# Attention with row maxima: where turned maxima and outputs pass, and how 72 items of row scores are dealt out

## The chip, the cores and the metric

One core of one Trainium2 chip runs the whole program. The metric is the device time of one execution in microseconds (us), lower is better. A core has five engines with a queue each: TensorE (PE in the profile, PEld for its weight loads), VectorE (DVE), ScalarE (ACT), GpSimd (POOL) and SyncE (SP), which here only issues transfers. They meet through semaphores. SBUF is the memory that all of them work on; PSUM is the small one that TensorE writes, in banks of 512 f32 columns by 128 partitions.

## What is computed

Two layers on x of shape (4, 2048, 256): each normalises x, runs an attention and a feed-forward gate on the result, and adds attention times silu(gate) to x. The second layer is the one that matters here:

```python
q, k, v = (x @ w + b for w, b in ((wq, bq), (wk, bk), (wv, bv)))   # 16 heads of 16
q, k = _apply_rope(q, k, sin, cos)
att = jnp.einsum('bhtd,bhsd->bhts', q, k) * scale
att = jnp.where(causal[None, None], att, -jnp.inf)
att = jax.nn.softmax(att, axis=-1)
y = jnp.einsum('bhts,bhsd->bhtd', att, v)
```

T is 2048. Its gate is a mixture of 8 experts, two per token, with places given out in order of the tokens; tokens are gathered and results scattered by a table.

## The kernel before

`layers_phase` does the first layer and the second layer's projections, `attend_phase` the second attention, `experts_phase` the experts, `combine_phase` the last sum. All of the change that moves work is in `attend_phase`.

**Two passes over the scores.** The attention runs over 16 groups (`NGROUPS`, 4 batches by 4 sets of `G` = 4 heads). The exponential needs each query's row maximum first. So every score is computed twice. *Row scores*, queries on the partitions, serve only for the maxima: TensorE writes them to `p1` (`NP1` = 2 buffers of two banks), and VectorE reduces them (L1850). *Key scores*, keys on the partitions, go to a ring of `NST` = 3 banks of `so`; the maximum has by then been put into two extra rows of the query operand `qs` as a high and a low f16 part, so ScalarE's exponential (L1812) takes the score less its maximum straight from PSUM to `ex`. The values' matmuls (L1755) multiply `ex` by `vs` into the fourth bank of `so`, called `ob`, one for a whole quarter.

**Order of work.** The 2048 queries are four quarters of 512 (`qc` 0 to 3). Causality gives 3, 7, 11 and 15 steps of key tiles to a quarter, `NS` = 36 steps with 4 heads each, so 144 exponentials a group; a step is two half-steps (two heads each), 72 in all, numbered 0 to 71. The last three steps of a quarter have masked key tiles, whose mask is added by small matmuls (L1645). TensorE's queue is written out by hand, half-step by half-step, in `half_step`: for either head the key scores, beside them (in the other half of the array's rows) the row scores of one item of a stream; then further items of that half-step alone; then, in `behind`, the values' matmuls of a step begun three half-steps ago. Quarters end with steps 2, 9, 20 and 35 (`ends`).

**The stream of row items.** A full group's stream `run` holds the items of its own quarter 3 and of the next group's quarters 0, 1 and 2 (`ahead` = 1): 30 + 6 + 14 + 22 = 72 items ("c") of up to 1024 columns for VectorE; masked ones are among them, and some are small (512) or come in two pieces (256 and 768). The first group's first three quarters are the *lead*, before the groups. Before the change `run` has eight more entries: four "t" and four "o". They pass through `p1` like an item, in its order:
- "t": the negated maxima `negmax` (L1856) of a quarter are transposed (L1704) two items after the quarter's last; VectorE writes the high part (L1863) and the low part (L1865) to `mT`, of which there is one; SyncE carries it into `qs` with eight small transfers (`maxima`, L1544), awaited by TensorE before the quarter's first key scores.
- "o": a quarter's output, copied from `ob` by ScalarE (`out_copy`, L1802), is transposed in four pieces (L1717); VectorE takes the reciprocal of the sums (L1836) and multiplies (L1839) into `yout`; SyncE writes it out (L1550). "o" stands four half-steps after the quarter's last step, for quarter 3 in the next group (`back` = 1). In the first group a dummy stands for that one.

The half-step of each entry comes from a balance of work:

```python
def slots(items):
    work = np.cumsum([sum(w + HW for _, _, _, w in x[4]) if x[0] == "c" else 2 * P for x in items])
    return [min(u for u in range(2 * NS) if step_work[u + 1] * work[-1] >= w * step_work[-1]) for w in work]
```

In a full group it puts two items into half-steps 14, 20, 31, 41 and 59, "t" into 2, 32, 38 and 52, "o" into 4, 10, 24 and 46, and no item into 2, 4, 19, 23 and 40; all others have one. `open_rows` waits (semaphore `mx`) until VectorE has finished the entry two places back; `open_keys` waits (`ex`) until ScalarE has taken the key scores three places back. The last group's stream (`tail`) has its own quarter 3 alone.

**GpSimd and SyncE.** GpSimd scatters the experts' table: 64 tiles, one after the other in a loop, two indirect transfers each (L1616 to L1621), and is then idle until it gathers the first tokens. SyncE's queue holds, for a group: maxima of quarter 2, the loads of two groups on, output 3 of the group before, outputs 0 and 1, maxima of quarter 3 and of the next group's 0, output 2, maxima of 1.

Of the kernel before, what the change touches and what calls it, by code (L numbers as in the profile page):

```python
# [19 lines left out]
ALU = mybir.AluOpType  # L20
# [10 lines left out]
P = 128  # L31
# [10 lines left out]
NT = T // P  # L42
# [1169 lines left out]
class FirstLoads:  # L1212


    def __init__(self, nc, ctx, io, dram):
        def sb(name, shape, dt=F32):
# [22 lines left out]
        self.sev = Events(nc, ctx, "es", dict(part=4, stat=2, sent=1, spread=1, scale=11), {"sent", "spread"},  # L1239
                          {"part", "stat", "sent", "spread", "scale"})  # L1240
        self.pev = Events(nc, ctx, "ew", dict(w0=2, w1=2, t0=1, t1=1, g0=TT, g1=TT, out0=TT, out1=TT),
                          {"w0", "w1", "t0", "t1", "g0", "g1", "out0", "out1"}, {"g0", "g1", "out0", "out1"})
        self.xev = Events(nc, ctx, "ex", dict(now=1, wh=4, wl=4, named=1), set())
# [25 lines left out]
    def part_size(self, dve, e, u, j, f):  # L1269
        w = (self.w1, self.w2)[j]  # L1270
        self.sev.done(dve.tensor_reduce(self.part_stat[:, u, j, f:f + 1], self.half_of(w, u, f), AX, ALU.max,
                                        apply_absolute_value=True), "part")

    def sizes(self, dve, e, u):
        self.sev.done(dve.tensor_reduce(self.stat[:, u, 1:2], self.b1[:, e:e + 1].rearrange("p o h -> p (o h)"), AX, ALU.max,
                                        apply_absolute_value=True), "stat")
        self.sev.wait(dve, "part", e, 4)
        self.sev.done(dve.tensor_reduce(self.stat[:, u, 0:3:2], self.part_stat[:, u], AX, ALU.max), "stat")

    def spread_sizes(self, sp, e, u):  # L1280
        self.sev.wait(sp, "stat", e, 2)
# [42 lines left out]
class LastLoads:  # L1324
# [7 lines left out]
    def __init__(self, nc, ctx, io, dram, soon):  # L1332
# [11 lines left out]
        names = {f"slot{k}" for k in range(self.SLOTS)}  # L1344
        self.into = Events(nc, ctx, "fi", dict.fromkeys(sorted(names), 2), names, names)
# [3 lines left out]
    def load(self, sp, n):  # L1349
        for name, dst in (("y", self.y), ("x1", self.x1)):  # L1350
            k = n % self.SLOTS
            src = self.dram[name][n * SEG:(n + 1) * SEG, :].rearrange("(t p) d -> p t d", p=P)
            self.into.done(sp.dma_start(dst[k], src), f"slot{k}")  # L1353
# [13 lines left out]
def attend_phase(nc, io, dram, keep, soon):  # L1367


    with ExitStack() as ctx:  # L1370
# [18 lines left out]
        mT = sb("mT", [QROWS, PART, P], F16)  # L1389
# [43 lines left out]
        def stream(quarters, turned):  # L1433
            out = []
            for (ahead, qc), t in zip(quarters, turned):
                chunks = quarter(ahead, qc)
                out += chunks[:2] + ([("t",) + t] if t else []) + chunks[2:]
            return out

        TURNED = 4
        turnings = [(2 * (ends[qc] + 1) + TURNED, 0, qc) for qc in range(SPB)]
        turnings = sorted((h - 2 * NS, 1, qc) if h >= 2 * NS else (h, back, qc) for h, back, qc in turnings)
# [4 lines left out]
        step_work = np.cumsum([0] + [steps[u // 2][1][-1][1] + steps[u // 2][1][-1][2] + 2 * P - HALF for u in range(2 * NS)])  # L1449

        def slots(items):
            work = np.cumsum([sum(w + HW for _, _, _, w in x[4]) if x[0] == "c" else 2 * P for x in items])
# [962 lines left out]
```

## Time and profile before

| | us |
|---|---|
| median of 3 runs (3125.85 to 3130.57) | 3129.96 |
| the profiled execution, its time | 3127.68 |
| its span, first to last instruction | 3125.9 |
| busy over the span: PE / DVE / ACT / POOL | 2827.6 / 2630.9 / 1919.0 / 663.6 |
| mean granted TensorE clock over the span | 0.974 of full |

Spans and busy times are of that one execution. The attention of layer 2 is the stretch from about 800 to 2285 us; the experts follow, and the last sum begins near 3000. In a row of busy time by window stand: the window, its length, then the busy us and the instructions of PE, PEld, DVE, ACT and POOL, the granted clock (1.00 is full), the mean busy share of the transfer engines and GB/s. In a timeline: start, length, engine and line, operation, what it writes <- what it reads, shape, how many in a row are merged, and in brackets the idle time before it and what ended that. In a list of groups: the same, with busy us and the mean ns of one behind the bar, then the idle time before them. PE's ends are modelled, so a busy PE is not one at its peak.

### The profile page before, as it was taken

The numbers are of one execution on the slowest core, as the hardware profiler recorded it, in microseconds if no ns is written. First come the engines' busy times: TensorE is split into PE (matmuls) and PEld (weight loads), VectorE is DVE, ScalarE is ACT, GpSimd is POOL, SyncE is SP. The second block draws the span as 40 slices with busy tenths as digits, with TensorE's granted clock in tenths as the row PEclk, the third lists the DMA queues.
The fourth block names the chain that finished last, engine by engine and source line by source line (L and its number), as shares of the span: only waits on it lengthen the run. The fifth ranks groups of instructions, "written<-read, shape, count | busy, mean of one in ns | idle before, by whom it ended". The sixth has DMA issues, their size and how long they took to land. (4 is left out here: it accounts for less than half of the span.)

```text
span 3125.9 us, 65727 instructions
## 1 busy us (share of the span) xinstructions
PE 2827.6 (90%) x26519; PEld 1517.1 (49%) x26520; DVE 2630.9 (84%) x3704; ACT 1919.0 (61%) x3446; POOL 663.6 (21%) x1035
## 2 busy tenths in 40 slices
PE   4888899882799999999999999999989999999987
PEld 3555555551243334333334333333356666666655
DVE  4888888876999999999999999999757787778667
ACT  2555555541388888888888888888844343433335
POOL 1343333342232222100000000000023333333300
PEclk9999999995699999999999999999999999999999
DMA  2233333326221323221122222110322221243247
GB/s 72 64 93 93 91 95 95 89 68 139 52 36 24 56 56 54 56 54 22 39 56 56 54 56 54 18 43 22 100 66 75 79 78 50 79 145 97 98 133 258
DMA packets 254883, 231.71 MB, mean 74 GB/s; under 512 B 62189, under 2 KB 237293, under 8 KB 254317
## 3 DMA queue, kind: packets, MB, share of 16 engines
q1 hardware_dynamic: 238200, 193.91, 24.5%
q0 software_dynamic: 16384, 33.64, 3.5%
q8 instruction: 210, 3.44, 0.5%
q14 instruction: 89, 0.72, 0.1%
HBM read 125.78 MB, written 101.07 MB: 73 GB/s over the span
## 5 line engine op out<-in xcount | busy, mean ns | idle before, releaser
L1812 ACT ACTIVATE at_ex<-at_so 128x512 f32<-128x512 f32 (+1 forms) x2304 | 1181.5, 576 | 331.0 <-PE at_so L1645 160.7
L1850 DVE TENSOR_REDUCE at_best<-at_p 128x2 f32<-128x1024 f32 (+3 forms) x1280 | 1280.9, 1058 | 95.5 <-PE at_p L1665 67.9
L1684 PE MATMUL at_so<-at_qs,at_ks 50*128 50x512 f16 (+3 forms) x2560 | 721.5, 351 | 11.7 <-ACT at_ex L1812 6.6
L1665 PE MATMUL at_p<-at_ks,at_qs 48*128 48x512 f16 (+3 forms) x2560 | 673.4, 357 | 57.0 <-DVE at_best L1850 54.6
L1755 PE MATMUL at_so<-at_ex,at_vs 128*32 128x256 f32 (+2 forms) x8704 | 695.8, 392 | 0.0
L2069 ACT ACTIVATE e_hh<-e_hb,e_b1act,e_shrink 128x512 f16<-128x512 f32 x256 | 199.1, 778 | 390.1 <-PE e_hb L2006 390.1
L1684 PEld LDWEIGHTS at_so<-at_qs,at_ks 50*128 50x128 f16 x2560 | 186.0, 93 | 469.1 <-ACT at_ex L1812 407.7
L1318 POOL DMA_INDIRECT e_xg<-s_xn,e_token x128 | 123.3, 964 | 1228.8 <-DVE e_token L1313 1049.4
L2035 PE MATMUL e_ob<-e_w2h,e_hh 128*128 128x256 f16 x1024 | 279.5, 273 | 12.4 <-DVE e_hl L2144 12.3
L1755 PEld LDWEIGHTS at_so<-at_ex,at_vs 128*32 128x32 f32 x8704 | 171.7, 108 | 226.4 <-issue 113.6
L2037 PE MATMUL e_ob<-e_w2h,e_hl 128*128 128x256 f16 x1024 | 279.2, 273 | 0.0
L2036 PE MATMUL e_ob<-e_w2l,e_hh 128*128 128x256 f16 x1024 | 279.2, 273 | 0.0
L1665 PEld LDWEIGHTS at_p<-at_ks,at_qs 48*128 48x128 f16 x2560 | 180.5, 93 | 114.6 <-DVE at_best L1850 108.6
L2141 DVE TENSOR_SCALAR e_h<-e_hb,e_b1sum 128x512 f32<-128x512 f32 x256 | 190.9, 746 | 35.1 <-ACT e_hh L2069 32.0
L2144 DVE SCALAR_TENSOR_TENSOR e_hl<-e_h,e_shrink,e_hh 128x512 f16<-128x512 f32 x256 | 192.5, 752 | 9.1
L2004 PE MATMUL e_hb<-e_xh,e_w1h 128*128 128x512 f16 x512 | 195.2, 381 | 3.1 <-issue 3.1
L2006 PE MATMUL e_hb<-e_xh,e_w1l 128*128 128x512 f16 x512 | 195.1, 381 | 0.0
L2005 PE MATMUL e_hb<-e_xl,e_w1h 128*128 128x512 f16 x512 | 195.1, 381 | 0.0
L1973 POOL DMA_INDIRECT s_eo<-e_og,e_table x128 | 137.4, 1073 | 248.2 <-DVE e_og L2154 221.3
L1645 PE MATMUL at_so<-at_identb,at_query_mask 64*128 64x64 bf16 x2048 | 177.6, 190 | 0.0
L1645 PE MATMUL at_p<-at_identb,at_key_mask 64*128 64x64 bf16 x2048 | 175.1, 191 | 0.0
L2154 DVE SCALAR_TENSOR_TENSOR e_og<-e_ob,e_restore,e_b2now 128x256 f32<-128x256 f32 x128 | 61.6, 481 | 127.2 <-PE e_ob L2037 127.0
(280 smaller groups left out, 4236.4 us busy)
## 6 DMA issues: line engine op xcount, KB each, us to landing
s_v<-a_v SPq DMA_DIRECT2D x64, 256.0 KB, 3.0
s_qk<-a_part SPq DMA_DIRECT2D x128, 128.0 KB, 2.4
at_vs<-s_v SPq DMA_DIRECT2D x32, 512.0 KB, 10.6
s_eo<-at_empty SPq DMA_DIRECT2D x16, 1024.0 KB, 7.6
e_w<-w SPq DMA_DIRECT2D x16, 1024.0 KB, 8.9
f_rows<-s_eo SPq DMA_DIRECT2D x32, 512.0 KB, 7.2
at_qs<-s_qk SPq DMA_DIRECT2D x96, 128.0 KB, 4.4
at_ks<-s_qk SPq DMA_DIRECT2D x96, 128.0 KB, 7.2
```

What stands on the lines that cost most here:

```text
L1645: return pe.matmul(out[:, half * HALF:(half + 1) * HALF], mask[rows, half, :], identb[rows, rows], start=False, stop=last)
L1665: last = pe.matmul(out, qs[rows, buf, p, qt * P:(qt + 1) * P], ks[rows, buf, p, ch * SEG:ch * SEG + w], start=True, stop=ch != qc)
L1684: last = pe.matmul(so[:, v % NST, at:at + w], ks[rows, r, p, kt * P:(kt + 1) * P], qs[rows, r, p, q0:q0 + w], start=True, stop=not diag)
L1755: last = pe.matmul(ob[h * HW:(h + 1) * HW, q0:q0 + w], vs[:, r, kt, h * HW:(h + 1) * HW], ex[:, (G * x + h) % NE, at:at + w], start=(kt == ...
L1812: ev.done(act.activation(ex[:, v % NE, 0:width], so[:, v % NST, 0:width], ACT.Exp, scale=exp_scale), "ex")
L1850: last = dve.tensor_reduce(best[:, row:row + PAIRS * TT + 1:PAIRS * TT, ch], p1[:, at % NP1, :, to:to + w], AX, ALU.max)
L2004: pe.matmul(out, ah, bh, start=(j == 0), stop=False)
L2005: pe.matmul(out, ah, bl, start=False, stop=False)
L2035: pe.matmul(out, high, w2h[:, u, m, :], start=(m == 0), stop=False)
L2036: pe.matmul(out, high, w2l[:, u, m, :], start=False, stop=False)
L2037: last = pe.matmul(out, low, w2h[:, u, m, :], start=False, stop=(m == HC - 1))
L2069: ev.done(act.activation(hh[:, m, :], hb[:, m % NH, :], ACT.Relu, bias=soon.b1act[:, u, m:m + 1], scale=soon.shrink[:, u:u + 1]), "hh")
```

## The change

- The stream is the 72 items alone, and item k is dealt to half-step k. `slots` and the work balance go.
- The transpositions become guests in the ring of key scores in `so`: `ring` numbers key scores and guests in TensorE's order, two plain semaphores count them (`st` filled, `ex_taken` taken), and each takes the next of the three banks. Turnings stand at fixed half-steps, ahead of its key scores: "t" two half-steps after the quarter's last item (31, 37, 51, and 2 of the next group), "o" where it was (10, 24, 46, 4).
- A turned maximum is taken by ScalarE in two copies, full f32 into `mfull` and f16 into `mT`; GpSimd subtracts for the low part. `mT` has two buffers, with a semaphore for each parity of quarters. A turned output is copied by ScalarE to `turned`; VectorE takes the reciprocal, two half-steps later in its order; GpSimd multiplies ("divide"). The first group's dummy goes.
- GpSimd's scatters are unrolled and dealt out, one after each "o" and after the "t" of quarter 1.
- Elsewhere: semaphores of sizes are merged, of the last phase's slots paired; the experts' copy of the bias `b2now` goes and `b2` is read instead.

Its core:

```diff
-        names = {f"slot{k}" for k in range(self.SLOTS)}
-        self.into = Events(nc, ctx, "fi", dict.fromkeys(sorted(names), 2), names, names)
+        names = {f"slots{k}" for k in range(self.SLOTS // 2)}
+        self.into = Events(nc, ctx, "fi", dict.fromkeys(sorted(names), 4), names, names)
...
-        mT = sb("mT", [QROWS, PART, P], F16)
+        mT = sb("mT", [QROWS, 2, PART, P], F16)
+        mfull = sb("mfull", [QROWS, 2, P])
+        turned = sb("turned", [P, 2, SEG])
...
-        lead = stream([(0, 0), (0, 1), (0, 2)], [None, (0, 0), (0, 1)])
-        run = stream([(0, 3), (1, 0), (1, 1), (1, 2)], [(0, 2), (0, 3), (1, 0), (1, 1)])
...
-        for h, back, qc in turnings:
-            k = min(k for k, u in enumerate(slots(run)) if u >= h)
-            run = run[:k] + [("o", back, qc)] + run[k:]
-        earliest = {("o", back, qc): h for h, back, qc in turnings}
-        slot_of = [int(u) for u in np.maximum.accumulate([max(u, earliest.get(x[:3], 0)) for u, x in zip(slots(run), run)])]
-        kept = [k for k, x in enumerate(run) if x[0] == "o" or x[1] == 0]
+        lead = quarter(0, 0) + quarter(0, 1) + quarter(0, 2)
+        run = quarter(0, 3) + quarter(1, 0) + quarter(1, 1) + quarter(1, 2)
+        assert len(run) == 2 * NS
+        slot_of = list(range(2 * NS))
+        kept = [k for k, x in enumerate(run) if x[1] == 0]
...
+        TURNED = 4
+        turnings = {}
+        for qc in range(SPB):
+            h = 2 * (ends[qc] + 1) + TURNED
+            turnings.setdefault(h % (2 * NS), []).append(("o", h // (2 * NS), qc))
+        turnings.setdefault(2, []).append(("t", 0, 2))
+        for ahead, qc in ((0, 3), (1, 0), (1, 1)):
+            closed = max(u for u, x in zip(slot_of, run) if x[1:3] == (ahead, qc))
+            turnings.setdefault(closed + 2, []).append(("t", ahead, qc))
+        def turned_before(g, u):
+            return [(kind, g + by, qc) if kind == "t" else (kind, g - by, qc) for kind, by, qc in turnings.get(u, [])
+                    if (g + by < NGROUPS if kind == "t" else g >= by)]
+        turn_after = [len(quarter(0, 0)) + 1, len(quarter(0, 0)) + len(quarter(0, 1)) + 1]
+        ring = {("t", 0, 0): 0, ("t", 0, 1): 1}
+        for g in range(NGROUPS):
+            for u in range(2 * NS):
+                for x in turned_before(g, u) + [("k", g, 2 * u), ("k", g, 2 * u + 1)]:
+                    ring[x] = len(ring)
+        ring["o", NGROUPS - 1, SPB - 1] = len(ring)
...
+        def wait_free(e, x):
+            if ring[x] >= NST:
+                e.wait_ge(ex_taken, ring[x] + 1 - NST)
...
+                def low_part(g, qc):
+                    ev.wait(pool, "mfull", g, qc + 1)
+                    pool.wait_ge(ex_taken, ring["t", g, qc] + 1)
+                    ev.done(pool.tensor_tensor(mT[:, qc % 2, 1], mfull[:, qc % 2], mT[:, qc % 2, 0], ALU.subtract), "mlow")
+                def divide(g, qc):
+                    ev.wait(pool, f"y_out{qc % 2}", g, qc // 2)
+                    ev.wait(pool, "rden", g, qc + 1)
+                    sums = turned[:, qc % 2].rearrange("p (t h w) -> p t h w", t=TT, w=HW)
+                    out = yout[:, qc % 2].rearrange("p t (h d) -> p t h d", d=HD)
+                    ev.done(pool.tensor_tensor(out, sums[:, :, :, 0:HD], rden[:, qc % 2].unsqueeze(3).to_broadcast([P, TT, G, HD]),
+                                               ALU.mult), "divided")
+                low_part(0, 0)
+                low_part(0, 1)
+                scattering = 0
+                for g in range(NGROUPS):
+                    for u in range(2 * NS):
+                        for kind, of, qc in turned_before(g, u):
+                            (low_part if kind == "t" else divide)(of, qc)
+                            if (kind == "o" or qc == 1) and scattering < NT:
+                                scatter(scattering)
+                                scattering += 1
                 pool.wait_ge(scattered, 16 * TOPK * NT)
                 pool.wait_ge(soon.xev.sem["named"], 1)
                 for q in range(2):
                     soon.gather(pool, 0, q)
+                divide(NGROUPS - 1, SPB - 1)
...
-                    if i == 0 and (not first or v >= NST):
-                        ev.wait(pe, "ex", g, v - NST + 1)
+                    at_ring = ring["k", g, v]
+                    if i == 0:
+                        wait_free(pe, ("k", g, v))
...
+                def turn_maxima(g, qc):
+                    x = "t", g, qc
+                    ev.wait(pe, "neg", g, qc + 1)
+                    wait_free(pe, x)
+                    pe.transpose(so[:, ring[x] % NST, 0:P], negmax[:], ident[:]).then_inc(st, 1)
+                def turn_outputs(g, qc):
+                    x = "o", g, qc
+                    ev.wait(pe, "oc", g, qc + 1)
+                    wait_free(pe, x)
+                    for t in range(TT):
+                        cols = slice(t * P, (t + 1) * P)
+                        last = pe.transpose(so[:, ring[x] % NST, cols], osb[:, qc % 2, cols], ident[:])
+                    last.then_inc(st, 1)
...
-                    while due_now and items[due_now[0]][0] != "c":
-                        rows_alone(g, r, use, g, LEAD, items, due_now[0])
-                        due_now = due_now[1:]
+                    for kind, of, qc in turned_before(g, 2 * s + p):
+                        (turn_maxima if kind == "t" else turn_outputs)(of, qc)
...
+                def take_maxima(g, qc):
+                    x = "t", g, qc
+                    src = so[0:QROWS, ring[x] % NST, 0:P]
+                    act.wait_ge(st, ring[x] + 1)
+                    if g > 0 or qc >= 2:
+                        ev.wait(act, f"m_in{qc % 2}", g, G * PART * (qc // 2))
+                    ev.done(act.activation(mfull[:, qc % 2], src, ACT.Copy, scale=1.0 / LIFT), "mfull")
+                    act.activation(mT[:, qc % 2, 0], src, ACT.Copy, scale=1.0 / LIFT).then_inc(ex_taken, 1)
+                def take_outputs(g, qc):
+                    x = "o", g, qc
+                    act.wait_ge(st, ring[x] + 1)
+                    if g > 0 or qc >= 2:
+                        ev.wait(act, "divided", g, qc - 1)
+                    act.activation(turned[:, qc % 2], so[:, ring[x] % NST], ACT.Copy).then_inc(ex_taken, 1)
...
+                            if h % PAIRS == 0:
+                                for kind, of, qc in turned_before(g, 2 * s + h // PAIRS):
+                                    (take_maxima if kind == "t" else take_outputs)(of, qc)
...
+                def denominators(g, qc):
+                    sums = turned[:, qc % 2].rearrange("p (t h w) -> p t h w", t=TT, w=HW)
+                    dve.wait_ge(ex_taken, ring["o", g, qc] + 1)
+                    ev.done(dve.reciprocal(rden[:, qc % 2], sums[:, :, :, HD]), "rden")
...
+                        before = ("t", g + ahead, qc - 1) if qc else ("t", g + ahead - 1, SPB - 1)
+                        if before in ring:
+                            dve.wait_ge(st, ring[before] + 1)
...
-                        xev.done(dve.tensor_copy(b2now[:, u:u + 1], b2[:, e:e + 1]), "now")
-                        xev.wait(dve, "now", e, 1)
...
-                                                         in1=b2now[:, u], op0=ALU.mult, op1=ALU.add), "oc")
+                                                         in1=b2[:, e], op0=ALU.mult, op1=ALU.add), "oc")
```

## Rows read from the trace of the kernel before

**Rows 1.** Busy time by window: the attention of layer 2, 800 to 2285 us
```profile
800.00:2285.00 1485.00, 1416.97 (x18123) 574.20 (x18121) 1347.29 (x1603) 1207.22 (x2368) 143.34 (x252) 0.99 0.24 48
```

**Rows 2.** The waits, 800 to 2285 us: total, times, longest
```profile
PEld at_so L1684 <- ACT at_ex L1812: 407.7, 1051, 0.9
```

**Rows 3.** Busy time by stretch, group 8
```profile
1558.33:1565.67 7.34, 7.20 (x101) 3.55 (x97) 6.05 (x10) 5.86 (x13) 0.00 (x0) 1.00 0.01 3
...
1582.99:1588.93 5.94, 5.15 (x66) 2.28 (x62) 5.09 (x8) 4.80 (x9) 0.00 (x0) 1.00 0.68 215
1588.93:1595.59 6.66, 6.66 (x78) 1.85 (x76) 6.66 (x7) 6.39 (x13) 0.00 (x0) 1.00 0.10 22
1595.59:1604.26 8.67, 8.02 (x123) 3.77 (x120) 7.95 (x13) 6.51 (x13) 0.00 (x0) 1.00 0.01 2
1604.26:1612.29 8.03, 7.64 (x114) 3.62 (x112) 6.96 (x10) 5.65 (x12) 0.00 (x0) 1.00 0.01 3
...
1620.35:1628.32 7.97, 7.36 (x83) 2.32 (x81) 7.67 (x10) 6.49 (x13) 0.00 (x0) 1.00 0.01 2
1628.32:1635.67 7.35, 6.95 (x84) 2.18 (x82) 7.15 (x8) 6.38 (x12) 0.00 (x0) 1.00 0.01 3
1635.67:1642.63 6.96, 6.96 (x98) 2.73 (x96) 6.77 (x8) 6.43 (x12) 0.00 (x0) 1.00 0.00 1
1642.63:1649.90 7.27, 7.27 (x120) 3.67 (x117) 7.26 (x7) 5.66 (x12) 0.00 (x0) 1.00 0.01 2
sum 91.57, PE 88.00 PEld 35.82 DVE 84.85 ACT 75.56 POOL 0.00; mean PE 7.33 PEld 2.99 DVE 7.07 ACT 6.30 POOL 0.00
```

**Rows 4.** Busy time, half-steps 6 to 9 of group 8
```profile
1565.67:1570.74 5.07, 4.86 (x45) 1.76 (x44) 4.90 (x7) 4.52 (x9) 0.00 (x0) 1.00 0.67 110
```

**Rows 5.** Timeline of TensorE (start, length, idle before in brackets), half-steps 31 and 32
```profile
1596.27 0.39 PE L1684 MATMUL at_so<-at_qs,at_ks 50*128 50x512 f16 x1
1596.27 0.60 PE L1665 MATMUL at_p<-at_ks,at_qs 48*128 48x512 f16 x2
...
1597.24 0.28 PE L1665 MATMUL at_p<-at_ks,at_qs 48*128 48x256 f16 x2 [0.31 <-DVE at_best L1850]
...
1599.27 0.30 PE L1704 MATMUL at_p<-at_ident,at_negmax 128*128 128x128 f32 x1 [0.34 <-DVE at_best L1850]
```

**Rows 6.** Timeline of ScalarE, half-step 33
```profile
1600.49 1.08 ACT L1812 ACTIVATE at_ex<-at_so 128x512 f32<-128x512 f32 x2 [0.83 <-PE at_so L1684]
```

**Rows 7.** Timeline of VectorE, group 8, half-steps 24 to 32
```profile
1589.18 8.00 DVE L1850 TENSOR_REDUCE at_best<-at_p 128x2 f32<-128x1024 f32 x7
...
1598.35 0.22 DVE L1856 TENSOR_REDUCE at_negmax<-at_best 128x16 f32<-128x64 f32 x1
```

**Rows 8.** Groups by line and shape, group 8 (busy, mean ns; idle before)
```profile
L1812 ACT ACTIVATE at_ex<-at_so 128x512 f32<-128x512 f32 x128 | 68.7, 600 | 13.9 <-PE at_so L1684 8.7 <-PE at_so L1645 3.5
L1850 DVE TENSOR_REDUCE at_best<-at_p 128x2 f32<-128x1024 f32 x57 | 66.6, 1219 | 4.5 <-PE at_p L1665 4.3
...
L1812 ACT ACTIVATE at_ex<-at_so 128x256 f32<-128x256 f32 x16 | 5.3, 381 | 2.1 <-PE at_so L1645 1.7
...
L1802 ACT ACTIVATE at_osb<-at_so 128x512 f32<-128x512 f32 x4 | 2.5, 617 | 0.0
...
L1839 DVE TENSOR_TENSOR at_yout<-at_p,at_rden 128x256 f32<-128x256 f32 x4 | 1.7, 424 | 0.1
```

**Rows 9.** Groups by line and shape, GpSimd, whole span
```profile
L1621 POOL DMA_INDIRECT s_table<-at_tok,at_idx x128 | 123.1, 962 | 77.2 <-POOL at_tok L1617 50.8 <-issue 26.4
L357 POOL TENSOR_TENSOR a_prod<-a_qk,a_rope 128x1024 f32<-128x1024 f32 x15 | 36.4, 2427 | 0.0
```

**Rows 10.** Timeline of SyncE's queue, 1600 to 1616 us
```profile
1600.30 13.33 SPq L1544 DMA_DIRECT2D at_qs<-at_mT  x16
```

**Rows 11.** Timeline of VectorE, the lead
```profile
783.59 0.28 DVE L1865 SCALAR_TENSOR_TENSOR at_mT<-at_p,at_mT 64x128 f16<-64x128 f32 x1
784.10 2.36 DVE L1850 TENSOR_REDUCE at_best<-at_p 128x2 f32<-128x1024 f32 x2 [0.23 <-PE at_p L1665]
```

More of the change, by code:

```diff
@@ L1431, in quarter @@
             return out
[L1433 to L1444, printed above, removed]
-        lead = stream([(0, 0), (0, 1), (0, 2)], [None, (0, 0), (0, 1)])
-        run = stream([(0, 3), (1, 0), (1, 1), (1, 2)], [(0, 2), (0, 3), (1, 0), (1, 1)])
-        step_work = np.cumsum([0] + [steps[u // 2][1][-1][1] + steps[u // 2][1][-1][2] + 2 * P - HALF for u in range(2 * NS)])
-        def slots(items):
-            work = np.cumsum([sum(w + HW for _, _, _, w in x[4]) if x[0] == "c" else 2 * P for x in items])
-            return [min(u for u in range(2 * NS) if step_work[u + 1] * work[-1] >= w * step_work[-1]) for w in work]
-        for h, back, qc in turnings:
-            k = min(k for k, u in enumerate(slots(run)) if u >= h)
-            run = run[:k] + [("o", back, qc)] + run[k:]
-        earliest = {("o", back, qc): h for h, back, qc in turnings}
-        slot_of = [int(u) for u in np.maximum.accumulate([max(u, earliest.get(x[:3], 0)) for u, x in zip(slots(run), run)])]
-        kept = [k for k, x in enumerate(run) if x[0] == "o" or x[1] == 0]
+        lead = quarter(0, 0) + quarter(0, 1) + quarter(0, 2)
[3 more added lines that the diff above has]
+        kept = [k for k, x in enumerate(run) if x[1] == 0]
         tail, tail_slot = [run[k] for k in kept], [slot_of[k] for k in kept]
@@ L1467, in closes @@
         def closes(items, k):
[L1469 to L1480 removed]
+            return not any(x[:3] == items[k][:3] for x in items[k + 1:])
+        TURNED = 4
[17 more added lines that the diff above has]
+        ring["o", NGROUPS - 1, SPB - 1] = len(ring)
         def parts_of(x):
@@ L1559, in group @@
                     more = g + 1 < NGROUPS
-                    items = run if more else tail
-                    maxima(r, 2, g, LEAD + turned_at(items, 0, 2))
+                    maxima(r, 2, g)
                     if g + 2 < NGROUPS:
@@ L1667, in open_rows @@
                         if ch == qc:
-                            masked = [("s1", out[:, w - P:w], key_mask, a, i == len(parts) - 1)]
+                            masked = [(ev.sem["s1"], out[:, w - P:w], key_mask, a, i == len(parts) - 1)]
                     if not masked:
-                        ev.done(last, "s1")
+                        last.then_inc(ev.sem["s1"], 1)
                     return masked
@@ new lines, in stream_item @@
+                    for i, (qt, ch, to, w) in enumerate(parts):
+                        row = qc * TT * G + p * TT + qt % TT
+                        last = dve.tensor_reduce(best[:, row:row + PAIRS * TT + 1:PAIRS * TT, ch], p1[:, at % NP1, :, to:to + w],
+                                                 AX, ALU.max)
+                    ev.done(last, "mx")
+                    if closes(items, k):
+                        ev.wait(dve, "mx", it, at + 1)
+                        before = ("t", g + ahead, qc - 1) if qc else ("t", g + ahead - 1, SPB - 1)
+                        if before in ring:
+                            dve.wait_ge(st, ring[before] + 1)
+                        rows = slice(qc * TT * G, (qc + 1) * TT * G)
+                        ev.done(dve.tensor_reduce(negmax[:, rows], best[:, rows, 0:qc + 1], AX, ALU.max, negate=True), "neg")
```

174 lines of the change are left out of this document (57 added, 117 removed).

## The prediction

> **What bounds the kernel now.** I read first where the time goes by stage: the attention of layer 2 runs from 800 to 2285 us, with TensorE busy 1417 us of 1485, VectorE 1347, ScalarE 1207 and the granted clock at 0.99 of full speed [rows 1]. The chain that ended last covers only the last 6% of the span and says nothing of this stage. The waits say who holds whom: TensorE's weight loads stand behind ScalarE's exponentials for 407.7 us [rows 2], mostly under matmuls that still run. So three engines are near their limit and hand a delay round two small rings.
>
> What decides is the pace inside one group. Group 8 takes 91.57 us for 72 half-steps (1558.33 to 1649.90); 16 times that fill 1465 of the 1485. [Rows 3] cut it at the first exponential of half-steps 0, 6, 14, 20, 24, 30, 36, 42, 48, 54, 60 and 66, so the twelve stretches hold 6, 8, 6, 4 and then eight times 6 of them; three in which the change moves little (6 to 13, 14 to 19, 42 to 47) are left out there, but are in the sum line. From them I take three rates. *Clean*: half-steps 24 to 29, one item of row scores each, 6.66 us, 1.11 a half-step, PE busy throughout. *Diagonal*: half-steps 66 to 71, one item each and masked key tiles, 7.27 us. *Turnover*: half-steps 6 to 9, in which one quarter's output leaves its only bank, 5.07 us [rows 4], 0.63 over four clean ones.
>
> Against these rates the dear stretches are 30 to 35 (8.67), 36 to 41 (8.03), 48 to 53 (7.97) and 54 to 59 (7.35). The rows of the first show why: at 1597.24 TensorE stood idle 0.31 us for a row maximum before a second item in the same half-step, and at 1599.27 again 0.34 before it could turn the maxima [rows 5]; ScalarE idled 0.83 us over it [rows 6]. An item's row scores start with the key scores, both at 1596.27, side by side in the array [rows 5]: an item that rides with key scores costs TensorE nearly nothing, a lone one costs its own time and a wait.
>
> **The change, part by part** (a full group, us).
>
> *One item per half-step.* 72 items in 72 half-steps; now five half-steps hold two, and 2, 4, 19, 23 and 40 hold none. Stretch by stretch, new minus old:
> 0 to 5: four items become six. TensorE carries them beside keys, but VectorE's 6.05 us [rows 3] lose two operations of 0.28 and one of 0.42 [rows 8, 11] and gain 2 x 1.13, so it is full: +0.25.
> 6 to 13: same work, two masked items: +0.05. 42 to 47: a turnover, masks and an output's transpositions, as now: -0.05.
> 14 to 19: a pair of small items goes, and it becomes a diagonal like the last six: -0.2.
> 20 to 23: a turnover with two split items, 5.07 + 2 x 0.12 (their masks, as the split half-steps of 60 to 65, 6.96 against 6.66): 5.3, -0.6.
> 24 to 29: last two items masked, and VectorE's full reductions start 1.13 apart (seven end after 8.00, each 1.22 long [rows 7, 8]), so 6 x 1.13: 6.8, +0.15.
> 30 to 35: 6.66, masks 0.5, one transposition 0.25, a wait of 0.1: 7.5, -1.15.
> 36 to 41: diagonal 7.27 with a transposition and its wait: 7.6, -0.45.
> 48 to 53: one transposition instead of a transposition and a pair: 7.2, -0.8.
> 54 to 59: 6.8, -0.55. 60 to 71: unchanged.
> Sum: -3.35.
>
> *The maxima's wait.* They are turned two half-steps after their last item, whatever VectorE does. In the trace that item was issued at 1596.27 and its negated maxima were ready at 1598.57, 2.30 later; two half-steps are 2.22 to 2.34 [rows 5, 7]. VectorE cannot fall further behind than the two banks of its ring let it, about 0.3 more. So 0 to 0.3 for each of four; 0.1 is in the stretches above.
>
> *Guests in the key ring.* Four maxima and four outputs a group take one of three banks, and ScalarE empties them: two copies of 64x128 and one of 128x512. The 128x512 copy is 0.62; no row shows the small one, between nothing and the 0.38 of a 128x256 exponential [rows 8], and I take 0.25, nearer the wider, since a fixed part is in each. ScalarE so gains 4 x (0.5 + 0.62) = 4.5 on 75.6 of 91.6, and has room: two exponentials take 1.08, each 0.60 long [rows 6, 8], so they can start 0.48 apart, and a clean half-step needs 0.96 of its 1.11. A guest needs the exponential three places back, which is done by then; the key scores that need the guest's bank come one half-step later, some 1.4 us after, and the copies are through by 1.0 to 1.3. On the path only at the group's start, where ScalarE already runs without a gap behind the output copy: +0.4, bounds 0 and 5.5 (4 x 0.76 and 4 x 0.62, hidden nowhere).
>
> *Off VectorE, onto GpSimd.* VectorE loses the two operations on each turned maximum (0.28 the longer) and the 0.42 product [rows 11, 8], 3.9 us a group, and keeps the reciprocal. GpSimd gets a 64x128 subtraction and a 128x256 product, between nothing and the 2.43 of a 1024-wide one [rows 9]; by width, with a fixed part, 0.5 and 0.8. Queued behind them are the scatters of the table, now five a group (64 of them end in the thirteenth group; the weights need them in the last) and each holds GpSimd for two issues of 0.96 and the idle between, 1.2 a tile [rows 9], some 3.5 us with its copies. SyncE's eight transfers for the maxima take under 6.7 us and start at 1600.30 today (two quarters' sixteen in 13.33 us [rows 10]); they are wanted at half-step 42, where the stretch before it ends, 1612.29 [rows 3]. They start a half-step earlier and some 1.5 us later (two copies, a subtraction), so 5 us are left of them; with more than these 5 us of delay TensorE would wait at half-step 42. SyncE's outputs wait for GpSimd in the same order, with whole half-steps to spare.
>
> *Elsewhere.* Lead: in each of two turnings two operations of 0.28 with their waits and 0.23 us of idle [rows 11] stand between the reductions, 1.0 each, -2.0 in all. First group: the dummy output and the stalls about it, -1. Last group: no items of a next one, stretches 0 to 29 only: about -0.5. End: after the last transpositions there come a copy of 0.62, a reciprocal, and GpSimd's 0.8 for VectorE's 0.42 [rows 8]: 0.62 + 0.4 + a wait, +1.1. The experts' eight bias copies lie under a TensorE that is hardly idle there: 0, at most a gain of the width of 128x256 by VectorE, 0.42 [rows 8], each. Merged semaphores of sizes and slots wait for loads long landed: 0.
>
> *Sum.* Per group -3.35 + 0.4 = -2.95. I count 0.45 of it as lost where catching up after a turnover meets a full VectorE, so -2.5, over 15 groups -37.5; with the rest (-2.0, -1, -0.5, +1.1) -39.9. The profiled execution took 3127.68 us, 2.3 under the median of the runs, so 3087.8 in its terms and 3090 as a median.
>
> **Rivals.** *More gain.* TensorE is idle 3.57 us of group 8 (88.00 busy [rows 3]) and VectorE sheds 3.9. If the idle of either goes whole, 15.5 groups x 3.8 gives 3071. Against it: four turnovers a group stay.
> *No gain: VectorE sets the pace.* With a full item everywhere, two reductions may no longer overlap. At 1.22 apart instead of 1.13, and the clean rate 1.11, 28 clean half-steps (the stretches from 24, 48, 54 and 60, and four before them) lose 0.11 each, 3.1 us, all of the gain: 3128. Seven starts 1.13 apart [rows 7] speak against it.
> The Trainium skill (VectorE: DVE Perf Modes, The DRAIN you can't avoid) says that a next operation starts only when the pipe is empty, though one that is not held starts earlier; by its first half this rival holds, and the row sides with the second.
> *Slower: the ring of three.* A guest makes it a ring of two. If ScalarE's queue, in which the guest stands ahead of its half-step's exponentials, lets TensorE wait for most of its copies, the whole 5.5 lands against the 3.35 of the stretches: 15.5 x 2.15 = +33, 3163. It decides from where 3.35 of the 5.5, about 60%, is on the path. For it: the 407.7 us behind exponentials [rows 2]; against: the slack worked out above.
> The Trainium skill (PSUM — Partial Sum Buffer, Engine vs sequencer instructions) calls ScalarE's queue a strict FIFO. By that rule nothing passes a guest whose transposition is late, which is this rival's condition.
> That the change doesn't do what it says can hardly be: the half-step of each item is its number.
>
> **How the numbers follow.** Forecast 0.58 (its own range 3075 to 3112), more gain 0.12, no gain 0.12, slower 0.18. A measurement of this kernel tells 0.2%, 6 us, from no change. Faster by more: 0.58 + 0.12 = 0.70; within: 0.12; slower: 0.18. The range 3066 to 3142 takes in the first three and the ring up to three quarters of its price (4.3 of 5.5), and leaves out most of the slower case.
>
> **What would show it.** Right: a group period of 88.5 to 89.5 us; half-steps 30 to 35 near 7.5; TensorE's waits for row maxima under 1 us a group; VectorE near 81 us busy a group, ScalarE near 80. Wrong: half-steps after a guest longer than their neighbours with TensorE waiting for ScalarE; a wait for transposed maxima above 0.3; a wait at half-step 42 for transfers; the small copies above 0.4 us.

## The result and the profile after

The median fell from 3129.5 to 3040.5 us (3037.5 to 3041.3), a ratio of 0.9716 (95% interval 0.9699 to 0.9733): 2.8% faster, more than twice what was forecast, and under the range's low end of 3066. The page of the changed kernel, span and busy time:

```profile
span 3038.1 us, 65651 instructions
PE 2784.8 (92%) x26518; PEld 1530.7 (50%) x26519; DVE 2569.4 (85%) x3503; ACT 1955.8 (64%) x3638; POOL 731.6 (24%) x1163
```

PE's busy time fell by 43 us and VectorE's by 61.5, ScalarE's and GpSimd's rose by 37 and 68. Where the 87.8 us of the span went, by the first exponentials of the groups in both traces: before the first group 1.1; the first group 6.7; the 14 groups after it 76.7, from 91.57 to 86.20 us for nearly every one; the last group 2.5; all that follows 0.8. Groups 1 to 4 gained up to 0.7 us more than the others (the first of them went from 92.55 to 86.53); in the kernel before they ran while GpSimd scattered in one loop, but no run takes the dealing out of the scatters by itself. So the experts and the last sum, with their removed copies and merged semaphores, gave nothing that can be seen, as forecast, and the matter is a group.

Busy time by stretch in group 8 of the changed kernel, cut at the same half-steps as [rows 3] (0, 6, 14, 20, 24, 30, ... ; 60 to 65 is left out):

```profile
1511.47:1519.28 7.81, 7.54 (x105) 3.84 (x101) 7.16 (x8) 6.58 (x16) 0.42 (x1) 1.00 0.02 4
1519.28:1528.75 9.47, 9.26 (x106) 3.65 (x104) 8.65 (x11) 9.15 (x18) 3.46 (x6) 1.00 0.86 130
1528.75:1535.84 7.09, 7.09 (x116) 3.66 (x114) 6.92 (x6) 5.66 (x12) 1.20 (x3) 1.00 1.11 209
1535.84:1541.03 5.19, 4.88 (x64) 2.10 (x63) 4.94 (x7) 5.01 (x10) 1.08 (x2) 1.00 0.77 244
1541.03:1547.70 6.67, 6.67 (x87) 2.41 (x85) 6.59 (x7) 6.37 (x14) 1.87 (x4) 1.00 0.10 22
1547.70:1555.08 7.38, 7.32 (x113) 3.58 (x109) 6.42 (x10) 6.81 (x14) 1.38 (x2) 1.00 0.03 4
1555.08:1562.38 7.30, 7.30 (x117) 3.38 (x113) 6.52 (x8) 5.94 (x15) 0.42 (x1) 1.00 0.02 3
1562.38:1569.79 7.41, 7.31 (x94) 3.24 (x92) 6.78 (x8) 7.07 (x15) 0.00 (x0) 1.00 0.00 1
1569.79:1576.87 7.08, 7.08 (x81) 2.14 (x78) 7.05 (x9) 6.74 (x14) 3.28 (x6) 1.00 0.11 21
1576.87:1583.43 6.56, 6.56 (x82) 2.26 (x80) 6.21 (x7) 6.34 (x12) 2.26 (x4) 1.00 0.02 4
...
1590.40:1597.67 7.27, 7.27 (x120) 3.68 (x116) 7.26 (x7) 5.66 (x13) 0.00 (x0) 1.00 0.01 2
sum 86.20, PE 85.25 PEld 36.66 DVE 81.27 ACT 77.76 POOL 15.37; mean PE 7.10 PEld 3.06 DVE 6.77 ACT 6.48 POOL 1.28
```

Against [rows 3], 30 to 35 went from 8.67 to 7.38, 48 to 53 from 7.97 to 7.08, 54 to 59 from 7.35 to 6.56, 36 to 41 from 8.03 to 7.30, 20 to 23 from 5.94 to 5.19, and 14 to 19 from 7.47 to 7.09; only 0 to 5 grew, 7.34 to 7.81. The last six are 7.27 in both. Two stretches that hold an output's transposition fell as well, 6 to 13 to 9.47 and 42 to 47 to 7.41; in the kernel before they were

```profile
1565.67:1575.52 9.85, 9.64 (x102) 3.22 (x100) 9.57 (x11) 8.82 (x17) 0.00 (x0) 1.00 0.86 123
1612.29:1620.35 8.06, 7.98 (x95) 3.20 (x95) 7.39 (x11) 6.92 (x13) 0.00 (x0) 1.00 0.08 17
```

TensorE is idle 0.95 us of the group instead of 3.57, and its busy time fell too, 88.00 to 85.25. In the lists of groups, the new operations of group 8:

```profile
L1638 POOL TENSOR_TENSOR at_yout<-at_turned,at_rden 128x256 f32<-128x256 f32 x4 | 2.5, 618 | 31.2 <-DVE at_rden L1869 31.2
L1830 ACT ACTIVATE at_turned<-at_so 128x512 f32<-128x512 f32 x4 | 2.4, 597 | 0.9 <-PE at_so L1733 0.9
...
L1631 POOL TENSOR_TENSOR at_mT<-at_mfull,at_mT 64x128 f16<-64x128 f32 x4 | 1.7, 423 | 24.2 <-ACT at_mT L1823 24.2
```

The small copy is 0.27 us (0.25 assumed), GpSimd's subtraction 0.42 (0.5) and product 0.62 (0.8). ScalarE's busy time of the group rose by only 2.2 us, 75.56 to 77.76, where the forecast had 4.5, since a copy starts before the operation ahead of it has ended. Two copies and the exponential behind them start 0.16 to 0.17 us apart:

```profile
1548.77 0.27 ACT L1822 ACTIVATE at_mfull<-at_so 64x128 f32<-64x128 f32 x1
1548.94 0.26 ACT L1823 ACTIVATE at_mT<-at_so 64x128 f16<-64x128 f32 x1
1549.10 1.07 ACT L1844 ACTIVATE at_ex<-at_so 128x512 f32<-128x512 f32 x2
```

And the waits of the same group (total, times, longest):

```profile
PEld at_p L1686 <- DVE at_best L1877: 1.6, 3, 0.7
PEld at_so L1724 <- DVE at_negmax L1886: 1.4, 3, 0.5
```

### The profile page after: what moved, and what is told of

Its sections match the earlier page's. It is cut to its first block and busy times, and to the rows that moved or that the text cites. A ratio compares the mean times of both kernels' runs of the same rounds, so it can differ in the third digit from the quotient of the medians.

```text
span 3038.1 us, 65651 instructions
## 1 busy us (share of the span) xinstructions
PE 2784.8 (92%) x26518; PEld 1530.7 (50%) x26519; DVE 2569.4 (85%) x3503; ACT 1955.8 (64%) x3638; POOL 731.6 (24%) x1163
## 5 line engine op out<-in xcount | busy, mean ns | idle before, releaser
L1686 PE MATMUL at_p<-at_ks,at_qs 48*128 48x512 f16 (+3 forms) x2560 | 713.7, 358 | 40.5 <-DVE at_best L1877 38.6
L1706 PEld LDWEIGHTS at_so<-at_qs,at_ks 50*128 50x128 f16 x2560 | 196.5, 93 | 451.3 <-ACT at_ex L1844 338.7
L1686 PEld LDWEIGHTS at_p<-at_ks,at_qs 48*128 48x128 f16 x2560 | 194.7, 93 | 71.1 <-DVE at_best L1877 70.1
L1666 PE MATMUL at_p<-at_identb,at_key_mask 64*128 64x64 bf16 x2048 | 195.1, 192 | 0.0
L1666 PE MATMUL at_so<-at_identb,at_query_mask 64*128 64x64 bf16 x2048 | 185.6, 190 | 0.0
L1666 PEld LDWEIGHTS at_so<-at_identb,at_query_mask 64*128 64x128 bf16 x2048 | 155.3, 96 | 40.5 <-issue 1.1
```

The costliest lines, as they stand in the source:

```text
L1666: return pe.matmul(out[:, half * HALF:(half + 1) * HALF], mask[rows, half, :], identb[rows, rows], start=False, stop=last)
L1686: last = pe.matmul(out, qs[rows, buf, p, qt * P:(qt + 1) * P], ks[rows, buf, p, ch * SEG:ch * SEG + w], start=True, stop=ch != qc)
L1706: last = pe.matmul(so[:, at_ring % NST, at:at + w], ks[rows, r, p, kt * P:(kt + 1) * P], qs[rows, r, p, q0:q0 + w], start=True, stop=not diag)
```

## The experiments

Each was timed beside the kernel before on one chip. A group's period is from first exponential to first exponential, the commonest of the fifteen in the profile. The kernel before had medians of 3129.5 to 3129.7 us beside most of them and 3127.3 beside the last four of the table, so kernels are compared by their ratios.

| kernel | median us | ratio, interval | period |
|---|---|---|---|
| before | 3129.5 | 1 | 91.57 |
| changed | 3040.5 | 0.9716 (0.9699 to 0.9733) | 86.20 |
| deal_alone | 3103.1 | 0.9913 (0.9897 to 0.9930) | 89.81 |
| guests_alone | 3093.7 | 0.9885 (0.9869 to 0.9902) | 89.67 |
| vector_keeps | 3077.1 | 0.9832 (0.9813 to 0.9852) | 88.07 |
| old_dealing_vector_keeps | 3135.7 | 1.0021 (1.0011 to 1.0030) | 92.09 |
| product_on_vector | 3066.5 | 0.9799 (0.9783 to 0.9816) | 87.79 |
| vector_busy | 3056.1 | 0.9771 (0.9755 to 0.9788) | 87.01 |
| copies_doubled | 3091.3 | 0.9875 (0.9859 to 0.9892) | 89.30 |
| turned_twice | 3075.5 | 0.9825 (0.9809 to 0.9842) | 87.95 |
| outputs_six_later | 3046.9 | 0.9735 (0.9719 to 0.9751) | 86.35 |
| one_mT | 3044.9 | 0.9737 (0.9721 to 0.9753) | 86.21 |
| maxima2_at_six | 3042.5 | 0.9726 (0.9710 to 0.9742) | 86.18 |
| maxima_three_later | 3039.2 | 0.9713 (0.9697 to 0.9730) | 86.02 |

**deal_alone.** The kernel before, with one item per half-step and "t" and "o" still in `p1`:

```diff
-        run = stream([(0, 3), (1, 0), (1, 1), (1, 2)], [(0, 2), (0, 3), (1, 0), (1, 1)])
+        dealt = quarter(0, 3) + quarter(1, 0) + quarter(1, 1) + quarter(1, 2)
...
+        for u, x in enumerate(dealt):
+            for y in at_start.get(u, []) + [x]:
+                run.append(y)
+                slot_of.append(u)
```

> The kernel before with one item of row scores in each of the 72 half-steps, transpositions still through p1 at half-steps 31, 37, 51, 2 and 10, 24, 46, 4, and VectorE still doing both operations on them. Theory A (the lone items of the double half-steps were the loss, wherever the transpositions pass): most of the gain, a group of 87.5 us, a median of 3055 to 3070. Rival B (the transpositions' passage through p1, with VectorE in the middle, was the loss): under a third of the gain, a group of 90 us or more, above 3100.

Nearly as rival B has it: 1.8 us a group, a third of the gain; the median lies above its 3100, the group just under its 90. Busy time by window, half-steps 0 to 5, 24 to 29, 36 to 41 and 48 to 53 of group 8, and the sum over the group:

```profile
1546.67:1555.12 8.45, 7.78 (x105) 3.81 (x101) 8.19 (x12) 5.94 (x14) 0.00 (x0) 1.00 0.01 3
...
1577.07:1584.39 7.32, 7.26 (x87) 2.50 (x88) 7.18 (x8) 6.58 (x13) 0.00 (x0) 1.00 0.10 20
...
1592.04:1600.10 8.06, 7.64 (x117) 3.46 (x113) 7.03 (x10) 5.66 (x12) 0.00 (x0) 1.00 0.01 3
...
1607.80:1615.69 7.89, 7.46 (x81) 2.15 (x78) 7.59 (x10) 6.58 (x13) 0.00 (x0) 1.00 0.01 3
...
sum 89.81, PE 87.44 PEld 36.66 DVE 85.15 ACT 75.32 POOL 0.00; mean PE 7.29 PEld 3.06 DVE 7.10 ACT 6.28 POOL 0.00
```

The stretches without a transposition are as in the changed kernel (14 to 19: 7.09, 54 to 59: 6.56 in both). These four, in which one passes through `p1` beside a full set of items (two in 0 to 5), are 0.6 to 0.8 us longer there, and the other three that hold one (6 to 13, 30 to 35, 42 to 47) 0.3 each. I read it so: the dealing takes away the gaps in which VectorE used to serve the transpositions.

**guests_alone.** The changed kernel with the old dealing:

```diff
-        slot_of = list(range(2 * NS))
+        slot_of = [0, 1, 3, 5, 6, 7, 8, 9, 10, 11, 12, 13, 14, 14, 15, 16, 17, 18, 20, 20, 21, 22, 24,
...
```

> The changed kernel with the 72 items dealt out to the half-steps of the kernel before (two in 14, 20, 31, 41, 59, none in 2, 4, 19, 23, 40); guests, two buffers of mT and GpSimd's part as changed. Theory A: the smaller part of the gain, a group of 89.5 to 90 us, a median of 3095 to 3105, with TensorE waiting for row maxima again in the double half-steps. Rival B: most of the gain, a group of 87 to 88 us, under 3070.

As theory A has it, with the period in its range and the median 1.3 us under it. But together the two runs bear out neither theory: dealing alone and guests alone each shorten the period by about a third of what both do. The double half-steps stay dear; half-steps 20 to 23, 30 to 35 and 54 to 59 are

```profile
1562.04:1568.09 6.05, 5.26 (x70) 2.34 (x70) 4.75 (x6) 5.29 (x10) 0.95 (x1) 1.00 0.70 216
...
1574.64:1582.98 8.34, 7.98 (x123) 3.76 (x120) 7.54 (x11) 6.83 (x14) 1.39 (x3) 1.00 0.02 3
...
1605.30:1612.71 7.41, 6.94 (x84) 2.18 (x82) 7.22 (x8) 6.38 (x12) 2.26 (x4) 1.00 0.03 3
```

against 5.19, 7.38 and 6.56 in the changed kernel.

**vector_keeps.** VectorE does low parts and products again, from SBUF:

```diff
                             if kind == "o":
                                 denominators(of, qc)
+                                divide(of, qc)
+                            else:
+                                low_part(of, qc)
```

> The changed kernel with the low part of the maxima and the product of the outputs done by VectorE from SBUF, two half-steps after their turning, instead of GpSimd; about 3.5 us a group more for VectorE. If relief of VectorE is what pays (it shed 3.9 us and its idle stays): a group of 89 us or more, 3085 and above. If only the order of TensorE's work pays: a group within 1 us of 86.2, a median of 3040 to 3055.

Between the two, 1.9 us a group, 37 us in all. Half-steps 6 to 13, 24 to 29 and 48 to 53 make 1.5 of it (9.47, 6.67 and 7.08 in the changed kernel). In group 9, one of the commonest length, they are

```profile
1627.90:1637.81 9.91, 9.09 (x106) 3.57 (x104) 9.54 (x13) 9.20 (x18) 0.00 (x0) 1.00 0.44 87
1650.09:1657.20 7.11, 7.05 (x86) 2.40 (x84) 6.92 (x8) 6.48 (x13) 0.00 (x0) 1.00 0.22 53
1679.52:1687.19 7.67, 7.10 (x81) 2.06 (x78) 7.53 (x10) 6.79 (x14) 0.00 (x0) 1.00 0.09 19
```

VectorE's timeline shows why: the product, behind its reciprocal, stands ahead of the full reductions of half-steps 27 to 29,

```profile
1653.58 0.24 DVE L1852 RECIPROCAL at_rden<-at_turned 128x16 f32<-128x16 f32 x1
1653.92 0.43 DVE L1864 TENSOR_TENSOR at_yout<-at_turned,at_rden 128x256 f32<-128x256 f32 x1
1654.27 3.48 DVE L1873 TENSOR_REDUCE at_best<-at_p 128x2 f32<-128x1024 f32 x3
```

and TensorE's for half-step 29 shows row scores that waited for a buffer of `p1`: they start 0.45 us after the key scores,

```profile
1655.10 0.39 PE L1689 MATMUL at_so<-at_qs,at_ks 50*128 50x512 f16 x1
1655.55 0.40 PE L1669 MATMUL at_p<-at_ks,at_qs 48*128 48x512 f16 x2
```

where in the changed kernel both start at once:

```profile
1546.04 0.39 PE L1706 MATMUL at_so<-at_qs,at_ks 50*128 50x512 f16 x1
1546.04 0.60 PE L1686 MATMUL at_p<-at_ks,at_qs 48*128 48x512 f16 x2
```

In clean half-steps VectorE needs 1.13 us an item and TensorE 1.11, so what VectorE loses it can't win back before a turnover. The median rose by more than the 30 us of 16 groups, as a few groups are longer still. In two of them the product waited for the transfer of an earlier output, once for 1.79 us:

```profile
1301.11 0.43 DVE L1864 TENSOR_TENSOR at_yout<-at_turned,at_rden 128x256 f32<-128x256 f32 x1 [1.79 <-DMA s_y<-at_yout]
```

**old_dealing_vector_keeps** is both of these edits together.

> Both at once: the items dealt out as before the change, and VectorE doing low parts and products; guests in the key ring as changed. If VectorE's relief pays only where every half-step has an item: within 10 us of the run with the old dealing and GpSimd's help (3093.7), since VectorE has gaps in the empty half-steps. If the two parts are independent: 37 us more, about 3131.

The first was my theory, and it fell: 42 us more than with GpSimd's help, so VectorE's relief pays in either dealing (1.4 points there, 1.2 here). With it four corners are known, of dealing and ring without GpSimd's help (ScalarE keeps the high part of the maxima in the ring's two, so a small relief of VectorE, 0.27 us four times a group, goes with the ring). Moving the transpositions into the ring costs 0.2 points with the old dealing and brings 0.8 with the new. The dealing brings 0.9 points in `p1` and 1.9 in the ring. So dealing and ring need each other, and relief adds by itself.

**product_on_vector** and **vector_busy** part the relief: the first gives only the product back, the second leaves it on GpSimd and adds a reduction of constants after each reciprocal.

```diff
                                 denominators(of, qc)
+                                dve.wait_ge(idle_done, idle[0])
+                                dve.tensor_reduce(busy[:], empty[:], AX, ALU.max).then_inc(idle_done, 1)
+                                idle[0] += 1
```

> The changed kernel with only the outputs' product back on VectorE (from SBUF, after the reciprocal and a wait); the low parts stay on GpSimd. Having both back cost 37 us of the median, 2.4 us a group, at half-steps 9, 29 and 50. If it is the product (0.42 us and a wait, four a group, in a queue that has no gap): 1.5 us a group or more, 3063 to 3080. If it is the low part, which then waits for ScalarE's copies: under 1 us a group, 3041 to 3055.

> The changed kernel with one VectorE reduction of 128x256 constants after each reciprocal, whose result nothing uses, about 0.4 us, four a group: the product's load without its place in the outputs' chain. If load alone costs (VectorE has no gap once every half-step has an item): about the same as with the product back on VectorE. If it was the product's wait or its readers: a group within 0.3 us of 86.2, 3040 to 3045.

The product makes 1.6 of the 1.9 us. The unrelated load (0.36 us, the product 0.43) costs 0.8, half as much. Most of the difference is the product's wait for the reciprocal just before it. In vector_keeps, above, the next reduction starts 0.69 us after the reciprocal; with the unrelated load it is 0.44,

```profile
1525.52 0.25 DVE L1873 RECIPROCAL at_rden<-at_turned 128x16 f32<-128x16 f32 x1
1525.68 0.36 DVE L1901 TENSOR_REDUCE at_busy<-at_empty 128x1 f32<-128x256 f32 x1
1525.96 3.48 DVE L1881 TENSOR_REDUCE at_best<-at_p 128x2 f32<-128x1024 f32 x3
```

and in the changed kernel 0.16:

```profile
1544.52 0.24 DVE L1869 RECIPROCAL at_rden<-at_turned 128x16 f32<-128x16 f32 x1
1544.68 3.42 DVE L1877 TENSOR_REDUCE at_best<-at_p 128x2 f32<-128x1024 f32 x3
```

So the product takes 0.53 us of VectorE's queue (0.69 less 0.16) and costs the period 0.40 on average of the four, the unrelated load takes 0.28 and costs 0.20. A group of the commonest length has no wait for the output's transfer.

**copies_doubled.** ScalarE copies each guest twice:

```diff
...
+                    once_more(turned[:, qc % 2], so[:, ring[x] % NST], 1.0)
+                    act.wait_ge(again_done, count[0])
                     act.activation(turned[:, qc % 2], so[:, ring[x] % NST], ACT.Copy).then_inc(ex_taken, 1)
```

> The changed kernel with each of ScalarE's guest copies made twice, one after the other with a wait between (about 1.1 us more for an output, 0.9 for a maximum on ScalarE's queue, some 4 x 1.5 = 6 us a group). If the guests' copies lie in ScalarE's slack, under a third of that shows: a group up to 88 us, a median under 3070. If they are on the path (the ring of three is the bound): 5 us or more a group, 3120 or more.

In between again: 3.1 us show. The trace has ScalarE held for 0.63 us more at an output and 0.47 at a maximum, 4.4 a group and not the 6 that I had estimated, so seven tenths are on the path, at half-steps 1, 3, 9, 23, 30, 36, 45 and 50. At three of the four outputs it is 0.54 of the 0.63: the slack that the first copies leave is about 0.1 us.

**turned_twice.** Eight transpositions for an output instead of four, to the same place:

> The changed kernel with each output's four transpositions made twice over, the same data to the same place. Moving the outputs by two half-steps took about 0.67 us from half-steps 9, 23 and 45 and gave it to 11, 25 and 47, so they seem to be on the path in full, 0.67 each, of which four starts 0.11 apart are 0.44. If so, doubling adds about 0.44 four times a group, 1.8 us: a group of 87.9 to 88.1 and 3066 to 3070. If TensorE has slack there: under 0.5 us a group, under 3048.

1.75 us a group, 0.44 at each output: nothing covers them. TensorE's timeline has one output's eight in

```profile
1503.08 1.09 PE L1733 MATMUL at_so<-at_ident,at_osb 128*128 128x128 f32 x8
```

and the changed kernel's four in

```profile
1523.27 0.66 PE L1733 MATMUL at_so<-at_ident,at_osb 128*128 128x128 f32 x4
```

so 0.43 us for four more, 0.11 each: all that they take is added to the period. The period is as expected, the median 5 us above its range: it rose by 35 us, more than the 28 of 16 groups. In the profiled execution five groups are 0.7 to 2.1 us longer than the commonest; in one of them TensorE stood 1.67 us and waited for no semaphore that the profile shows. Most other traces have one to four such groups, up to 3.4 us longer, and the changed kernel's none; why stays open.

**outputs_six_later** (`TURNED` = 6), **maxima_three_later** (`closed + 3`), **maxima2_at_six** (quarter 2's maxima at half-step 6) move guests:

> The changed kernel with outputs turned six half-steps after the quarter's last step instead of four (12, 26, 48 and 6). If the turnover's rest (half-steps 9, 23 and 45 take 1.82 to 1.95, against 1.71 to 1.82 before) is the output guest's: 0.1 each less, a group of 85.7 to 86.0. If it is the quarter's single output bank alone: no change within 0.1 us a group, 3040.

> The changed kernel with the maxima of quarters 3, 0 and 1 turned three half-steps after their last item instead of two. If TensorE waits there for VectorE's negated maxima (half-steps 30, 36 and 50 take 1.37 to 1.40 us in the changed kernel, against 1.10 to 1.23 in the one before): these fall by 0.2 to 0.3 each, a group of 85.4 to 85.7 us, a median of 3030 to 3036. If what is long there is the transposition and the copies themselves: the time moves one half-step on, a group within 0.1 of 86.2.

> The changed kernel with the maxima of quarter 2 turned at half-step 6 instead of 2. If this guest costs because it stands behind the output copy at the group's turnover (half-steps 0 to 5 are the only stretch that became longer, 7.37 to 7.82): 0.2 to 0.4 us a group less, a median of 3034 to 3037. If a guest costs the same anywhere: within 0.1 us a group, 3040.

Of the first, half-steps 9 and 11:

```profile
1526.33:1527.46 1.13, 1.13 (x14) 0.34 (x12) 1.13 (x3) 1.13 (x3) 0.31 (x1) 1.00 1.06 138
1528.50:1530.37 1.87, 1.87 (x26) 1.09 (x28) 1.55 (x2) 1.58 (x4) 1.25 (x2) 1.00 1.07 138
```

and the same two in the changed kernel:

```profile
1522.64:1524.46 1.82, 1.82 (x22) 0.75 (x24) 1.55 (x2) 1.65 (x5) 1.19 (x2) 1.00 1.05 144
1525.41:1526.59 1.18, 1.18 (x22) 0.59 (x20) 1.18 (x2) 1.13 (x4) 0.00 (x0) 1.00 1.01 135
```

0.69 us moved from 9 to 11, as a whole: the long half-step of a turnover is its guest (0.44 of it the four transpositions, by turned_twice; the rest was not parted), not the single output bank. Neither of my cases had it so. The period grew by 0.15, so a guest costs nearly the same wherever it stands. The maxima one half-step later won 0.18 us a group, less than the 0.5 to 0.8 expected of a true wait; most of the time moved on with them. So the waits for negated maxima of the table above (1.4 us a group at the weight loads), which this run no longer has, lie almost wholly under matmuls that still run. The third changed nothing (its guest's 0.3 us moved from half-step 1 to 5), so my reason for the growth of half-steps 0 to 5 fell as well. The intervals of all three ratios overlap the changed kernel's; only the first kernel's median, 6 us higher, hints at a difference.

**one_mT.** One buffer for turned maxima:

> The changed kernel with one buffer for the turned maxima, its writer waiting for the transfers of the quarter before. Turnings 31 and 37 are six half-steps (about 7 us) apart and eight transfers take about 5 us to issue and 2 to land. If the second buffer is needed: ScalarE stands at half-step 37 for a part of a us and TensorE behind it, a group 0.3 us or more longer, 3046 or above. If not: within 0.1 us a group, 3040.

As if the buffer were not needed: the period is the same. The waits from 1100 to 2100 us have one row that the changed kernel lacks:

```profile
ACT at_mfull L1824 <- DMA at_qs<-at_mT: 3.1, 1, 3.1
```

In one group ScalarE stood 3.1 us for the transfers at half-step 36, and that group took 89.03 us. The second buffer is insurance against a late transfer; the median can't tell its worth from nothing.

## Why the prediction was wrong

Right were the direction, the place and the mechanism's first half: lone items in double half-steps. The step that failed is the sum of a group, -2.5 us where -5.4 was measured. By its terms:

| half-steps | forecast | measured |
|---|---|---|
| 0 to 5 (with the guest's 0.4) | 8.0 | 7.81 |
| 6 to 13 | 9.9 | 9.47 |
| 14 to 19, 20 to 23 | 7.27, 5.3 | 7.09, 5.19 |
| 24 to 29 | 6.8 | 6.67 |
| 30 to 35, 36 to 41 | 7.5, 7.6 | 7.38, 7.30 |
| 42 to 47 | 8.0 | 7.41 |
| 48 to 53, 54 to 59 | 7.2, 6.8 | 7.08, 6.56 |

The stretches are 2.4 us too dear, and the 0.45 held back did not come: 2.86 in all.

- **The outputs' way out of `p1` and off VectorE was put at nothing (1.0 us).** 6 to 13 and 42 to 47 were left as they were, "same work" and "as now". But in the kernel before the half-step behind an output's transposition was long (10 and 46), and in the changed kernel it is not:

```profile
1570.74:1572.07 1.33, 1.33 (x15) 0.27 (x12) 1.22 (x2) 1.09 (x3) 0.00 (x0) 1.00 1.19 148
1617.72:1619.18 1.46, 1.46 (x25) 0.59 (x21) 1.18 (x3) 1.17 (x3) 0.00 (x0) 1.00 0.10 21
...
1524.46:1525.41 0.95, 0.95 (x14) 0.28 (x12) 0.87 (x1) 0.95 (x3) 0.79 (x1) 1.00 1.07 142
1567.68:1568.63 0.95, 0.95 (x14) 0.28 (x12) 0.87 (x1) 0.95 (x3) 0.00 (x0) 1.00 0.00 0
```

  deal_alone, which still uses `p1`, has 1.32 and 1.34 there. In 6 to 13 the ring alone is not enough, since with VectorE unrelieved (vector_keeps) 0.44 comes back one half-step earlier.
- **VectorE's relief had no term, yet VectorE being full was charged (0.6 us).** I worked out 3.9 us less for VectorE and then took 0.45 and, in 24 to 29, 0.15 for it being full. Without the relief such charges are due: 0.44 each in 6 to 13 and 24 to 29 and 0.59 in 48 to 53 (vector_keeps). With it hardly anything of them is left. The relief is worth 1.9 us a group by the runs, but not all of that is the forecast's error: its clean rates for 24 to 29 and 48 to 53 hold only with the relief, so there it was counted without my knowing. That these stretches came out near is in part luck.
- **Small allowances on one side (1.3 us).** Masks, waits for maxima and the guest at the group's start came to 0.1 to 0.3 too much in each of seven stretches. A wait on a weight load is mostly hidden. So a sign of being right failed (1.6 us a group of waits for row maxima, not under 1) and one of being wrong came (a wait of 0.5 for negated maxima, above 0.3), and the second cost at most 0.18 us a group (maxima_three_later); the first was not tested.
- **The last group** was put at -0.5, for stretches 0 to 29 only, and gained 2.5: these fell by 1.0, and half-steps 30 to 35, which I had left out, by 1.3.
- **The bound of the "more gain" rival was wrong.** It took TensorE's idle 3.57 us as the most that could be won. But busy time fell too, by 2.75 beside the idle's 2.62. Only 0.56 of that comes with the dealing alone (87.44 in deal_alone), the rest when the transpositions had left `p1` as well; row scores that start beside key scores, as in the rows under vector_keeps, are one way to it, but how much they make was not parted.
- *The rival of the ring of three* did not come: with one set of copies the ring costs little, with two much. Its slack was seen, but it is small, about 0.1 us at an output. A guest held ScalarE for 0.3 us at most in group 8 (0.9 for the four outputs, in the list above). What a late one does shows in one_mT alone: the exponentials behind the copy waited with it for the 3.1 us. This agrees with the Trainium skill (PSUM — Partial Sum Buffer, Engine vs sequencer instructions), by which ScalarE's queue is a strict FIFO.
- *The rival of VectorE's pace* did not come either: reductions of 1.22 us still start 1.13 apart (three take 3.48, in vector_keeps' timeline above), so of the sentence in the Trainium skill (VectorE: DVE Perf Modes, The DRAIN you can't avoid) it is again the second half that the trace sides with: one that isn't held starts earlier.
- One term went the other way: the end, forecast +1.1, lies within a stretch behind the last group that as a whole gained 0.8 us. Lead and first group: -3 forecast, -2.4 measured beyond an average group's -5.4.

## What to carry to other kernels

Price every part of a change by a term of its own, also what an engine is relieved of: where two engines are within 2% of each other's pace, a small operation on the slower one shows for the most part (here three quarters of what it takes of the queue, its wait for the operation before it included). Spreading work evenly takes away the gaps in which other operations were served, so the two belong together: here the even dealing alone brought a third of the gain, and the ring with neither it nor GpSimd's help none. And before a rate read from a trace goes into a sum, ask what is already in it; moving one operation by two steps tells.

## What was not expected of the hardware

The f32 transpositions of 128x128 (the rows under turned_twice) follow each other at 0.11 us, and nothing took any of that time away: four more cost the period 0.44. A whole item of row scores beside key scores, by contrast, shares their time: in the changed kernel too, every clean half-step has both and takes 1.11 us (24 to 29: 6.67 for six).
